# Attention layer: the turn of the softmax sums moved from TensorE's 128x128 tiles to VectorE's 32x32 blocks

**Trace summary.** How to read it: one execution, slowest core, us unless ns; L and a number is a source line. 1 busy time by engine, 2 the same in 40 slices (tenths; PEclk the granted TensorE clock), 3 DMA queues, 4 the chain that set the end, 5 groups by cost and what they waited for, 6 DMA issues and landing times.

```text
span 3785.6 us, 45148 instructions
## 1 busy us (share of the span) xinstructions
PE 3614.9 (95%) x15968; PEld 2871.5 (76%) x15968; DVE 2803.9 (74%) x2707; ACT 2236.9 (59%) x2422; POOL 2454.9 (65%) x1360
## 2 busy tenths in 40 slices
PE   7888889999999999999999999999999999999998
PEld 5666667777777777777787777877777777777876
DVE  6777777777777777777777777777777777777772
ACT  4655565656665666555656566656565656665652
POOL 2655666766676667666666676667666766676763
PEclk9999999999999999999999999999999999999998
DMA  3322233333332333333332433233333333322343
GB/s 101 96 78 88 84 109 112 108 132 111 118 106 101 129 122 120 103 118 106 121 119 94 140 108 129 98 102 136 113 118 104 106 132 105 126 95 84 120 150 125
DMA packets 184575, 423.25 MB, mean 112 GB/s; under 512 B 21920, under 2 KB 32800, under 8 KB 184352
## 3 DMA queue, kind: packets, MB, share of 16 engines
q1 hardware_dynamic: 184352, 420.37, 32.9%
HBM read 326.18 MB, written 93.72 MB: 111 GB/s over the span
## 4 chain that ended last, share of the span: by engine, by line
PE 75%; DVE 10%; ACT 5%; issue 4%; POOL 3%; DMA 2%; SPq 1%; POOLq 0%; DVEq 0%; ACTq 0%
PE ps_c L885 23%; PE ps_m L915 10%; PE ps_s L994 8%; PE ps_s L996 8%; PE ps_o L945 7%; PE ps_o L948 7%; PE ps_c L903 7%; DVE sums L812 4%; ACT work L650 2%; POOL pl L555 2%; PE ps_m L1025 2%; DVE nmx L736 2%; DMA qb<-max_row 1%; ACT work L661 1%; ACT ph L654 1%
## 5 line engine op out<-in xcount | busy, mean ns | idle before, releaser
L555 POOL TENSOR_TENSOR pl<-work,ph 128x1024 fp32r<-128x1024 f32 x768 | 1873.9, 2440 | 1184.6 <-DVE sums L812 844.2
L650 ACT ACTIVATE work<-ps_s 128x1024 f32<-128x1024 f32 x768 | 785.0, 1022 | 1081.3 <-PE ps_s L996 1077.9
L736 DVE TENSOR_REDUCE nmx<-ps_m 128x1 f32<-128x1024 f32 x764 | 932.4, 1220 | 361.9 <-PE ps_m L915 361.8
L812 DVE TENSOR_TENSOR sums<-sums,work 128x1024 f32<-128x1024 f32 x576 | 890.8, 1547 | 108.0 <-ACT work L650 104.9
L654 ACT ACTIVATE ph<-work 128x1024 fp32r<-128x1024 f32 x768 | 815.2, 1061 | 24.3
L915 PE MATMUL ps_m<-ka,qa 128*128 128x512 f32 x1528 | 504.5, 411 | 97.6 <-POOL qa L517 46.7
L994 PE MATMUL ps_s<-qa,ka 128*128 128x512 f32 x1536 | 515.5, 417 | 33.6 <-DMA qb<-max_row 32.3
L945 PE MATMUL ps_o<-ph,v 128*128 128x512 f32 x1536 | 488.2, 399 | 2.3 <-DVE work L825 2.3
L996 PE MATMUL ps_s<-qb,kb 65*128 65x512 f32 x1536 | 490.1, 401 | 0.0
L948 PE MATMUL ps_o<-pl,v 128*128 128x512 f32 x1536 | 484.9, 397 | 3.4 <-POOL pl L555 3.4
L885 PE MATMUL ps_c<-xh,wqk_h 128*128 128x512 f32 x1152 | 454.3, 394 | 8.8 <-DVE xl L698 7.3
(11 more groups left out here) (144 smaller groups left out, 4598.4 us busy)
## 6 DMA issues: line engine op xcount, KB each, us to landing
w_h<-wo_hi_scratch SPq DMA_DIRECT2D x86, 384.0 KB, 4.3
w_l<-wo_lo_scratch SPq DMA_DIRECT2D x86, 384.0 KB, 5.3
wqk_h<-w_hi_scratch SPq DMA_DIRECT2D x84, 384.0 KB, 4.2
wqk_l<-w_lo_scratch SPq DMA_DIRECT2D x84, 384.0 KB, 4.6
work<-inv_scratch SPq DMA_DIRECT2D x96, 256.0 KB, 3.6
o_scratch<-oh SPq DMA_DIRECT2D x94, 256.0 KB, 2.0
o_scratch<-ol SPq DMA_DIRECT2D x94, 256.0 KB, 2.3
work<-x_dram SPq DMA_DIRECT2D x90, 256.0 KB, 3.0
```

Of the source, the lines that this page charges most:

```text
L555: nc.gpsimd.tensor_tensor(pl[:, s % 2, :], p_f[:, s % 2, :], ph[:, s % PH, :].bitcast(F32), ALU.subtract).then_inc(p_lo, 1)
L650: nc.scalar.activation(p_f[:, s % 2, :], ps_s[:], ACT.Exp, scale=SCALE).then_inc(p_exp, 1)
L736: nc.vector.tensor_reduce(nmx[:, hd % 2, m:m + 1], bank[:], AX_X, ALU.max, negate=True).then_inc(max_done, 1)
L812: nc.vector.tensor_tensor(sums[:], p_f[:, (s - 1) % 2, :] if t == 1 else sums[:], p_f[:, s % 2, :], ALU.add).then_inc(p_sum, 1)
```

**Old kernel.**

- time, median of 3: 3790.53 us (3787.83 to 3792.26)
- the profiled execution: 3787.35 us, span 3785.6 us
- PE busy: 3614.9 us, 95% of the span
- DVE busy: 2803.9 us, 74%
- POOL busy: 2454.9 us, 65%
- ACT busy: 2236.9 us, 59%
- chain that ended last: PE 75%, DVE 10%, ACT 5%, issue 4%, POOL 3%
- granted TensorE clock, mean: 0.986 of full speed

**Computes.**

```python
x = x + conv(gn(x))                    # x: (8, 768, 32, 32)

def conv(x, in_proj_w, in_proj_b, out_proj_w, out_proj_b):
    xs = x.reshape(b, c, s).transpose(0, 2, 1)          # s = 1024
    qkv = xs @ in_proj_w.T + in_proj_b
    q, k, v = split into 12 heads of 64
    scores = einsum('bhqd,bhkd->bhqk', q, k) / sqrt(64)
    attn = softmax(scores)
    out = einsum('bhqk,bhkd->bhqd', attn, v)
    out = out @ out_proj_w.T + out_proj_b
```

**Modification.** VectorE's transpose turns each 32x32 block of `sums` in place of its block into `ps_m`; then a row of `ps_m` holds, in each of 32 blocks of columns, the 32 partial sums of one query, and a reduction over each block leaves `part`, 128x32. TensorE turns `part` once to 32x128, in which each of the 1024 queries has four sums. VectorE adds those four in step `t` = 2 and takes the reciprocal into the row tile. The eight TensorE turns of `sums`, the reciprocal of a 128x8 tile and the copy of the row are gone.

```diff
-        den = sb("den", [P, KT])
-        dinv = sb("dinv", [P, KT])
-        inv_row = sb("inv_row", [KT, P])
+        part = sb("part", [P, BLOCKS])              # BLOCK = 32, BLOCKS = S // BLOCK = 32
+        den = sb("den", [BLOCKS, BLOCK])
+        inv_row = sb("inv_row", [BLOCKS, BLOCK])
...
 # SyncE: spread_rcp
-                sp.dma_start(inv_dram[hd % 2].rearrange("(t p) -> t p", p=P), inv_row[:]).then_inc(inv_out, 16)
+                sp.dma_start(inv_dram[hd % 2].rearrange("(c k) -> c k", k=BLOCK), inv_row[:]).then_inc(inv_out, 16)
...
 # VectorE
-                if hd and t == 1:
-                    dve.wait_ge(den_turned, hd)
-                    nc.vector.tensor_reduce(den[:], ps_m[:].rearrange("p (t k) -> p t k", k=P), AX_X, ALU.add).then_inc(den_done, 1)
-                    dve.wait_ge(den_done, hd)
-                    nc.vector.reciprocal(dinv[:], den[:]).then_inc(den_inv, 1)
...
                 if hd and t == 2:
-                    dve.wait_ge(inv_turned, hd)
+                    dve.wait_ge(part_turned, hd)
+                    nc.vector.tensor_reduce(den[:], ps_m[0:BLOCKS, 0:P].rearrange("c (b k) -> c k b", k=BLOCK), AX_X,
+                                            ALU.add).then_inc(den_done, 1)
+                    dve.wait_ge(den_done, hd)
                     wait(dve, inv_out, 16 * (hd - 1))
-                    nc.vector.tensor_copy(inv_row[:], ps_m[0:KT, 0:P]).then_inc(inv_copied, 1)
+                    nc.vector.reciprocal(inv_row[:], den[:]).then_inc(inv_copied, 1)
...
                     if t == 1:
-                        wait(dve, den_turned, hd)
+                        wait(dve, sums_turned, hd)
...
+                if hd and t == 0:                    # behind read_q, ahead of the statistics
+                    dve.wait_ge(p_sum, (KT - 1) * hd)
+                    dve.wait_ge(max_copied, min(hd + 1, HEADS))
+                    nc.vector.transpose(ps_m[:], sums[:]).then_inc(sums_turned, 1)
+                    dve.wait_ge(sums_turned, hd)
+                    nc.vector.tensor_reduce(part[:], ps_m[:].rearrange("p (c k) -> p c k", k=BLOCK), AX_X, ALU.add).then_inc(part_done, 1)
...
 # TensorE
-                if hd and t == 0:
-
-                    pe.wait_ge(p_sum, (KT - 1) * hd)
-                    wait(pe, max_copied, min(hd + 1, HEADS))
-                    if s < TILES and b + 1 < B and pair == PARTS and g == 8:
-                        pe.wait_ge(mean_read, b + 2)
-                    for k in range(KT):
-                        last = nc.tensor.transpose(ps_m[:, k * P:(k + 1) * P], sums[:, k * P:(k + 1) * P], ident[:])
-                    last.then_inc(den_turned, 1)
                 if hd and t == 1:
-                    pe.wait_ge(den_inv, hd)
-                    nc.tensor.transpose(ps_m[0:KT, 0:P], dinv[:], ident[:]).then_inc(inv_turned, 1)
+                    pe.wait_ge(part_done, hd)
+                    nc.tensor.transpose(ps_m[0:BLOCKS, 0:P], part[:], ident[:]).then_inc(part_turned, 1)
```

More of the change, by code:

```diff
@@ L30, in conv_attention_kernel @@
     UNIT = CT * P
+    BLOCK = 32
+    BLOCKS = S // BLOCK
     LAG = 2
@@ L230, in conv_attention_kernel @@
         pv = sem("pv")
-        den_turned = sem("den_turned")
+        sums_turned = sem("sums_turned")
+        part_done = sem("part_done")
+        part_turned = sem("part_turned")
         den_done = sem("den_done")
-        inv_turned = sem("inv_turned")
         inv_copied = sem("inv_copied")
-        den_inv = sem("den_inv")
         bot = sem("bot")
@@ L1037, in _ @@
                 if s < TILES and b + 1 < B and pair == PARTS and g in (7, 9):
-                    pe.wait_ge(*((max_done, KT * (2 * n + 2)) if g == 7 else (den_inv, 2 * n + 1)))
+                    pe.wait_ge(*((max_done, KT * (2 * n + 2)) if g == 7 else (part_done, 2 * n + 1)))
                     mean(b + 1, g // 9)
```

**After the run.** Run time stayed within half a per cent, up by 0.18%.

| | before | after |
|---|---|---|
| time, median of 19 runs each | 3791.67 us | 3797.65 us |
| ratio of the times | | 1.0018 (95%: 1.0011 to 1.0024) |
| the profiled execution, its span | 3787.35 us, 3785.6 us | 3795.93 us, 3794.1 us |
| PE busy | 3614.9 us | 3543.7 us |
| DVE busy | 2803.9 us | 2952.0 us |

What follows compares the result with a forecast made beforehand. The prediction took TensorE to bound the kernel where the change acts: 3790.5 us, less 83.5 us for the eight turns, plus 15 us for the first maximum product's wait, gives 3722 us, range 3702 to 3754 us.

Steps and rivals of the forecast that it cites:

- 96 x 0.87 = 83.5 us off the chain: At head borders, removing TensorE's eight 128x128 turns of the sums, 0.87 us each head, takes 83.5 us off over 96 heads.
- the two engines slow each other: VectorE and GpSimd slow each other at times, which pulls the time upwards; no size given.
- 0.25 us was forecast: The first maximum product waits for VectorE's small reduction and reciprocal: 0.25 us in some 60 heads, 15 us taken back.
- about 0.5 us together: Small reduction and then reciprocal on VectorE, where the 0.28 us copy stood: about 0.5 us in all.
- The transpose of 128x1024 was put at 1.22 us: VectorE's added transpose had no priced row; estimated at the 1.22 us of the reduction of the same tile.
- ended before the next addition could start: VectorE's transpose, reduction and statistics end at about 1999.7, before the next addition at 2000.33: about 0.6 us to spare.
- the strongest way to a slower kernel: VectorE's float32 transpose takes 4.9 us, 3.1 us past its slack per head: about 4020 us; chance of slower 0.05.

**Why the prediction was wrong.**

The heads are worked in pairs: of the 94 head borders with maximum products, 47 lie between two pairs and 47 inside a pair. The first maximum product needs a copy of the queries' high part that GpSimd makes just ahead of it (the cast). The main cause: at the borders inside a pair the time of the first maximum product is set by GpSimd and by VectorE's additions, which can't run beside GpSimd's instructions, and not by TensorE's turns; and there the shorter TensorE stage let VectorE's addition get ahead of GpSimd's cast by some hundredths of a microsecond. With the cast put first again by one wait on VectorE, the changed kernel took 0.9914 of the time of the kernel before (3763.96 against 3796.83 us on one chip) instead of 1.0018; with the cast held until the end of that addition in the kernel before, nothing else changed, that kernel took 3851.18 us instead of 3796.83.

- **The step that failed: 96 x 0.87 = 83.5 us off the chain.** The prediction read one border, between two pairs of heads, and took its chain for all 96. With seven of the eight turns simply left out of the kernel before, and nothing added, the time was 3793.6 us against 3787.89 us: taking the turns away brought nothing by itself. Inside a pair, a subtraction of GpSimd for `ol` (the low part of the outputs, 1.28 us) falls into the border, and from 2028.53 us of the trace before to the end of the cast at 2043.90 us GpSimd has no idle time but its waits for VectorE. The first addition of the head started 0.9 us earlier relative to the projection and took 1.0 us longer, up to the same point, 1.09 us behind the end of GpSimd's subtraction. With the cast put first again, the way from a head's first scores to its first maximum product took 12.36 us in the median inside pairs, against 12.28 us before the change: at 25 of these borders nothing of the 0.87 us came off, and over all 47 together 13 us.
- **The lost turn, not foreseen.** Inside pairs the casts that came behind the addition rose from 10 to 44 of 47, most of them 1.56 us long instead of 0.61. The prediction had a sentence that the two engines slow each other and that this pulls upwards, but gave it no size. Putting the cast first again was worth about 40 us (1.0018 to 0.9914), over half of the 76 us between 3722 and 3797.65 us.
- **Between pairs the mechanism held, the size was off.** There the 0.87 us came off and the longer reduction and reciprocal took some back: from the first scores of the head to the first maximum product 12.21 us became 11.69 in the median. That is 0.52 us of gain, and 0.87 - 0.52 = 0.35 us given back where 0.25 us was forecast. The small reduction (0.28 us) and the reciprocal (0.34 us) replaced a copy of 0.28 us; the two had been taken for about 0.5 us together.
- **TensorE's clock.** A longer wait ahead of the first product sometimes brings a stretch at half clock. One of them, with the stretches on either side of it (columns: us, busy time of PE, PEld, DVE, ACT and POOL, granted clock, DMA share, GB/s):

```profile
1121.00:1128.50 7.50, 5.53 (x25) 4.08 (x23) 6.43 (x6) 5.86 (x7) 6.19 (x3) 1.00 0.53 175
1128.50:1131.90 3.40, 3.28 (x8) 2.63 (x9) 1.87 (x2) 0.00 (x0) 0.81 (x2) 0.50 0.54 152
1131.90:1135.00 3.10, 3.10 (x15) 2.48 (x14) 1.23 (x1) 2.09 (x2) 2.19 (x1) 1.00 0.45 171
```

  TensorE had been idle for 2.09 us before 1128.62, and then ran at the lower level, 1.2 GHz, for 3.4 us; the heads that began so were mostly 1.5 to 1.6 us longer than the others. In the middle of the run (560 to 3690 us) there were 3 of these stretches before and 11 after: about 8 x 1.55 = 12 us. Of the 11, 9 stand at borders inside pairs, so they fall into the time up to the next border between pairs. There the median saving of 0.51 us would make 47 x 0.51 = 24 us, less these 12 us leaves 12 us, and 15.4 us were found. The Trainium skill, "TensorE: Matmul & The Clock Gate", Part 1, states these two levels and that the lower one comes after idle time. The trace agrees on the levels, and on the idle time in part: of the 30 first maximum products inside pairs with 2.04 to 2.60 us of idle time ahead of them in that part of the run, 9 were followed by the lower level and 21 were not.
- **What was right.** The transpose of 128x1024 was put at 1.22 us and took 1.243; it and its reduction ended before the next addition could start (VectorE then idled for 0.56 us at the border shown); the strongest way to a slower kernel named there, a transpose of four times that price, did not happen. VectorE was busy for 148 us more. About 133 us of that are added instructions (119.3 us of transposes, and 59.6 us of small reductions and reciprocals in place of 46.3 us of reciprocals and copies); the first additions, held up by GpSimd, took 38.5 us more, and other instructions somewhat less. The added work is not what made the kernel slower: without it, with seven turns left out, the time was the same within the intervals (ratio 1.0014 against 1.0018).

From each first maximum product to the next, the times that end at a border between pairs sum to 15.4 us less than before and those that end inside a pair to 26.4 us more: +11.0 us, where the profiled span grew by 8.5 us; the other -2.5 us lie ahead of and behind these. What remains open is why a wait for the cast at the borders between pairs, where it came first anyway, made the changed kernel slower still (ratio 1.0043; the same wait cost the kernel before 0.12%), and how much the change could bring if GpSimd's work at the border inside a pair were moved as well: with the order put right the gain was 33 us of the 83.5 us that the prediction took off, and no run took GpSimd off that chain.

**What to carry to other kernels.**

A kernel that repeats a stage may do it under two or more neighbourhoods: read the chain of waits at one border of each kind before a saving is multiplied by the number of borders. An engine 95% busy is still not the bound of the stage where its work is taken off, if what follows waits for another engine at the end. Where two engines exclude each other, ask which of them comes first after the change, to hundredths of a microsecond; if the order matters, fix it with a wait rather than leave it to a race, and count what the wait holds up on the other side (here 0.50 us in the median behind each such border).

**What the runs showed of the hardware.**

- VectorE's addition of two SBUF tiles and GpSimd's instructions don't run side by side: the addition of 128x1024 took 1.22 us alone, and when it started during an instruction of GpSimd it ended 1.07 to 1.18 us behind that instruction's end (377 of 377 in the trace before). The other way round, a cast of 0.61 us that came behind an addition's start took 1.49 to 1.57 us and ended 0.46 to 0.47 us behind the addition. The Trainium skill, "SBUF — State Buffer", section "SBUF: two separate sides", calls this an exclusive lock held for the whole instruction, taken by whoever starts first. The traces agree on the whole instruction, and on who starts first down to about 0.05 us; in 8 borders the trace has the cast starting 0.01 to 0.05 us ahead, and it still had to wait.
- VectorE's 32x32 transpose of a 128x1024 float32 tile from SBUF to PSUM took 1.24 us, as long as the reduction of the same tile (1.22 us), and ran beside GpSimd's casts without making either longer: all 96 overlapped an instruction of GpSimd and took 1.24 to 1.26 us, and the cast at 2034.24 us, in the midst of the transpose of 2033.78 to 2035.02, took 0.61 us.
